# Inverse square roots split between GpSimd and VectorE in the group stage of a ViT block with routed experts

### What does this kernel compute?

```python
h = jnp.concatenate([cls_tok, tok_ref(x)], axis=1)            # 64 x 198 x 192
h = h + attn_ref(layernorm(h))
h = h + ffn_ref(layernorm(h))

def attn_ref(x):
    q, k, v = split(x @ in_proj_weight.T + in_proj_bias)      # 12 heads of 16
    attn = einsum(normalize(q), normalize(k)) * exp(min(logit_scale, log 100))
    return (softmax(attn) @ v * head_scale) @ out_w.T + out_b  # over the 64 images

def gate(x):
    scores = softmax(x @ gate_w.T); s = scores + gate_b
    # the best two of four groups of two experts, then the best two experts in them
    return weights, idx
```

### What does the change do?

The root's guess and the first two Newton rounds give way to a power of -0.5 on GpSimd; one Newton round stays on VectorE. The input of each root is made somewhat earlier, and other work stands between. ScalarE writes the key halves ahead of the query halves and does the gate's exponential after the first exponentials of the attention. The ranks compare the three tiles in one operation instead of tile by tile. Some semaphores are merged.

```diff
-            def rsqrt(y, v, w):
-                link(dve.tensor_scalar(y.bitcast(I32), v.bitcast(I32), -0.5, RSQRT_GUESS, ALU.mult, ALU.add))
-                for _ in range(NEWTON):
-                    link(dve.scalar_tensor_tensor(out=w, in0=y, scalar=-0.5, in1=y, op0=ALU.mult, op1=ALU.mult))
-                    link(dve.tensor_tensor(w, w, v, ALU.mult))
-                    link(dve.scalar_tensor_tensor(out=y, in0=w, scalar=1.5, in1=y, op0=ALU.add, op1=ALU.mult))
+            def newton(y, v, w, root):
+                dve.wait_ge(s_roots, root + 1)
+                link(dve.scalar_tensor_tensor(out=w, in0=y, scalar=-0.5, in1=y, op0=ALU.mult, op1=ALU.mult))
+                link(dve.tensor_tensor(w, w, v, ALU.mult))
+                link(dve.scalar_tensor_tensor(out=y, in0=w, scalar=1.5, in1=y, op0=ALU.add, op1=ALU.mult))
...
+            def row_root_of(g):
+                pool.wait_ge(s_roots_in, row_root(g) + 1)
+                pool.tensor_tensor(rstd2[:, :], veps2[:, :], neg_half[:, 0:1].broadcast_to([T, GT]), ALU.pow).then_inc(s_roots, 1)
+            def head_root_of(g):
+                pool.wait_ge(s_roots_in, head_root(g) + 1)
+                pool.tensor_tensor(rnorm[:, :, :].rearrange("p u h -> p (u h)"),
+                                   norm2[:, :, :].rearrange("p u h -> p (u h)"),
+                                   neg_half[:, 0:1].broadcast_to([T, GT * 2 * H]), ALU.pow).then_inc(s_roots, 1)
...
             for g in range(GROUPS):
+                if g + 2 < GROUPS:
+                    row_root_of(g + 2)
                 count(g)
                 if g + 2 < GROUPS:
+                    head_root_of(g + 2)
                     low_k(g + 2)
+                if g + 1 < GROUPS:
+                    expert_root_of(g + 1)
                 dispatch(g)
...
-                    for side, rows in enumerate((slice(0, 2), slice(0, 4, 2))):
+                    for side, rows in ((1, slice(0, 4, 2)), (0, slice(0, 2))):
...
                     input_high(i)
-                    gate(i)
                 exponentials(i + 1, 0)
                 if not first:
+                    gate(i)
                     shared_up(i, 0)
...
-                for r in range(GT):
-                    other = values[:, r, :][:, None, :].broadcast_to([T, n, n])
-                    own = values[:, r, :][:, :, None].broadcast_to([T, n, n])
-                    dve.tensor_tensor(cmp[:, r, :, :], other, own, ALU.is_gt)
-                    last = dve.tensor_tensor(eq[:, r, :, :], other, own, ALU.is_equal)
-                link(last)
+                other = values[:, :, None, :].broadcast_to([T, GT, n, n])
+                own = values[:, :, :, None].broadcast_to([T, GT, n, n])
+                dve.tensor_tensor(cmp, other, own, ALU.is_gt)
+                link(dve.tensor_tensor(eq, other, own, ALU.is_equal))
...
                 if not first:
                     input_low(i)
+                if front:
+                    row_variances(i + 2, par, loads)
+                if not first:
                     gate_logits(i)
                 if front:
-                    rows(i + 2, par, loads)
+                    rows(i + 2, par)
...
                 divide(i + 1)
+                if front:
+                    norms(i + 2)
+                    limited_norms(i + 2)
                 if not first:
                     read_counts(i)
                 if front:
-                    norms(i + 2)
                     scales(i + 2)
                     unit_qk(i + 2)
                     low_q(i + 2)
                 residual(i + 1, 1 - par, not first)
+                expert_variances(i + 1)
                 if not first:
                     place(i, par)
                 expert_rows(i + 1, 1 - par, landed)
```

More of the change, by code:

```diff
@@ L234, in vit_block @@
         rstd2 = sb("rstd2", [T, GT])
+        neg_half = sb("neg_half", [T, 1])
         half_y2 = sb("half_y2", [T, GT * 2 * H])
@@ L282, in vit_block @@
         s_const2 = sem("s_const2")
-        s_expand = sem("s_expand")
         s_setup2 = sem("s_setup2")
@@ L380, in vit_block @@
         s_stored = sem("s_stored")
-        s_dummy = sem("s_dummy")
+        s_roots_in = sem("s_roots_in")
+        s_roots = sem("s_roots")
         s_iotas = sem("s_iotas")
@@ L408, in vit_block, with row_root, head_root, expert_root @@
         s_add = [sem(f"s_add{n}") for n in range(RING)]
+        def row_root(g):
+            return 0 if g == 0 else 2 if g == 1 else 3 * g - 1
+        def head_root(g):
+            return 1 if g == 0 else 3 if g == 1 else 3 * g
+        def expert_root(g):
+            return 4 + 3 * g if g < GROUPS - 1 else 3 * GROUPS - 1
         def up_half(ps, n):
@@ L524, in _ @@
                 sp.dma_start(slots[k][DUMMY:SLOTS, :].rearrange("(r p) c -> p r c", p=T),
-                             pads_sb[:, EXPERTS:PADS, k:k + ROW]).then_inc(s_dummy, 16)
+                             pads_sb[:, EXPERTS:PADS, k:k + ROW]).then_inc(s_pads, 16)
             for i in range((GROUPS - 3) // 2):
@@ L533, in _ @@
             pads_of(sp, 0)
-            sp.wait_ge(s_dummy, 32)
             sp.wait_ge(s_tab, 1)
@@ L537, in _ @@
                 sp.wait_ge(s_scat[n], SCATTERED[n])
-            sp.wait_ge(s_pads, 32 * EXPERTS)
+            sp.wait_ge(s_pads, 32 * EXPERTS + 32)
             def load_rows(k, j, r):
@@ L572, in _ @@
             pe.wait_ge(s_const, CONST_LANDED)
-            pe.wait_ge(s_setup_v, 1)
+            pe.wait_ge(s_setup_v, 2)
             pe.wait_ge(s_setup_p, 4)
@@ L1166, in _ @@
             act.wait_ge(s_const, CONST_LANDED)
-            act.wait_ge(s_setup_v, 1)
+            act.wait_ge(s_setup_v, 2)
             act.wait_ge(s_setup_p, 4)
@@ L1521, in _ @@
                 .then_inc(s_setup_p, 1)
+            pool.memset(neg_half[:, :], -0.5)
             pool.memset(ones_sb[:, :], 1.0).then_inc(s_iotas, 1)
@@ L1534, in _ @@
             pool.wait_ge(s_iotas, 6)
-            pool.wait_ge(s_setup_v, 1)
+            pool.wait_ge(s_setup_v, 2)
             def split_w_up(n):
@@ L1582, in low_k @@
                 for u in range(GT):
-                    pool.wait_ge(s_hi2, g * (2 * GT) + (2 * u + 2))
+                    pool.wait_ge(s_hi2, g * (2 * GT) + (2 * u + 1))
                     pool.tensor_tensor(stack2[:, u, H:2 * H, 1:4:2, :],
@@ L1612, in dispatch, with expert_root_of @@
                             payload[:, par, u, k:k + ROW], None).then_inc(s_scat[par], 16)
+            def row_root_of(g):
[6 more added lines that the diff above has]
+                                   neg_half[:, 0:1].broadcast_to([T, GT * 2 * H]), ALU.pow).then_inc(s_roots, 1)
+            def expert_root_of(g):
+                pool.wait_ge(s_roots_in, expert_root(g) + 1)
+                pool.tensor_tensor(rstd2[:, :], veps2[:, :], neg_half[:, 0:1].broadcast_to([T, GT]), ALU.pow).then_inc(s_roots, 1)
+            row_root_of(0)
+            head_root_of(0)
             low_k(0)
@@ L1619, in _ @@
             pool.wait_ge(s_pads_made, 2)
+            row_root_of(1)
+            head_root_of(1)
             low_k(1)
+            expert_root_of(0)
             for g in range(GROUPS):
+                if g + 2 < GROUPS:
+                    row_root_of(g + 2)
                 count(g)
                 if g + 2 < GROUPS:
+                    head_root_of(g + 2)
                     low_k(g + 2)
+                if g + 1 < GROUPS:
+                    expert_root_of(g + 1)
                 dispatch(g)
@@ L1657, in _ @@
             dve.tensor_scalar(neg_ident[:, :], ident_sb[:, :], -1.0, None, ALU.mult)
-            dve.tensor_tensor(embed_add[:, :, :], embed_add[:, :, :], pos_sb[:, :, :], ALU.add).then_inc(s_expand, 1)
-            dve.wait_ge(s_expand, 1)
+            dve.tensor_tensor(embed_add[:, :, :], embed_add[:, :, :], pos_sb[:, :, :], ALU.add).then_inc(s_setup_v, 1)
+            dve.wait_ge(s_setup_v, 1)
             dve.wait_ge(s_setup_p, 4)
@@ L1866, in _, with variances @@
             assert base[0] + steps[0] == FIRST_STEPS + 0, steps[0]
-            def layer_norms(dst, src, landed, done):
+            def variances(src, landed):
                 for u in range(GT):
@@ L1879, in layer_norms, with normalized @@
                 link(last)
-                link(dve.tensor_tensor(veps2[:, :], mv2[:, :, 1], veps2[:, :], ALU.add))
-                rsqrt(rstd2[:, :], veps2[:, :], half_y2[:, 0:GT])
+                dve.tensor_tensor(veps2[:, :], mv2[:, :, 1], veps2[:, :], ALU.add).then_inc(s_roots_in, 1)
+            def normalized(dst, src, root, done):
+                newton(rstd2[:, :], veps2[:, :], half_y2[:, 0:GT], root)
                 for u in range(GT):
@@ L1884, in layer_norms, with row_variances, rows @@
                                       ALU.subtract, ALU.mult).then_inc(done, 1)
-            def rows(g, par, loads):
-                layer_norms(xn2, h_in[:, par, :, :], (s_h_in[par], loads * 32), s_xn2)
+            def row_variances(g, par, loads):
```

(41 more changed lines are left out.)

### What did one profiled run look like?

How to read it: one execution, slowest core, us unless ns; L and a number is a source line. 1 busy time by engine, 2 the same in 40 slices (tenths; PEclk the granted TensorE clock), 3 DMA queues, 4 the chain that set the end, 5 groups by cost and what they waited for, 6 DMA issues and landing times.

```text
span 3692.9 us, 85387 instructions
## 1 busy us (share of the span) xinstructions
PE 3101.5 (84%) x28231; PEld 2632.6 (71%) x28232; DVE 2485.8 (67%) x8313; ACT 1962.9 (53%) x5023; POOL 829.9 (22%) x804
## 2 busy tenths in 40 slices
PE   6798998998988988986888888888888888598994
PEld 5677777777777777774667676776676776488884
DVE  4666666666666666664777777777777777566662
ACT  2455555555555555553555555555555555266663
POOL 1100000000000000001122222222222222277785
PEclk8999999999999999997988888888888888699997
DMA  2111011010110110100100111101000010266667
GB/s 68 44 33 33 25 33 30 27 33 26 32 33 25 33 33 25 33 20 11 37 27 27 32 27 33 28 27 27 27 27 27 27 27 27 60 104 102 100 103 151
DMA packets 138873, 151.47 MB, mean 41 GB/s; under 512 B 19633, under 2 KB 122049, under 8 KB 138472
## 3 DMA queue, kind: packets, MB, share of 16 engines
q1 hardware_dynamic: 96904, 107.12, 10.8%
q0 software_dynamic: 40608, 40.93, 7.1%
q10 hardware_dynamic: 1152, 0.80, 0.1%
HBM read 85.03 MB, written 73.47 MB: 43 GB/s over the span
## 4 chain that ended last, share of the span: by engine, by line
PE 52%; DVE 28%; issue 9%; ACT 7%; POOL 1%; DVEq 1%; SPq 1%; DMA 0%; POOLq 0%; ACTq 0%
PE bank L599 7%; PE bank L1107 6%; DVE row_max L1785 5%; PE bank L819 4%; PE bank L697 3%; PE bank L979 3%; PE bank L703 3%; PE bank L625 3%; ACT work_r L1199 2%; PE bank L879 2%; PE bank L1126 2%; DVE work_r L1913 2%; PE bank L884 2%; PE bank L686 2%; PE bank L822 2%
## 5 line engine op out<-in xcount | busy, mean ns | idle before, releaser
L1217 ACT ACTIVATE work<-bank 99x396 f32<-99x396 f32 x768 | 347.0, 502 | 540.5 <-PE bank L703 539.5
L1785 DVE TENSOR_REDUCE row_max<-bank 99x2 bf16<-99x396 f32 x768 | 401.2, 564 | 112.1 <-PE bank L686 107.1
L1547 POOL TENSOR_TENSOR work_r<-work,work_r 99x384 fp32r<-99x384 f32 x128 | 110.0, 876 | 1462.8 <-ACT work_r L1199 1462.8
L1642 POOL DMA_INDIRECT acc<-work x216 | 337.9, 1564 | 110.5 <-ACT work L1490 55.3
L697 PE MATMUL bank<-work_r 128*99 128x396 f32 x768 | 318.3, 414 | 39.6 <-DVE row_max L1785 29.7
L686 PE MATMUL bank<-work_r 128*99 128x198 f32 x1536 | 262.6, 280 | 88.1 <-DVE row_max L1785 82.2
L844 PE MATMUL bank<-ident_sb,work_r 128*128 128x128 f32 x1188 | 236.7, 375 | 117.0 <-POOL work_r L1584 117.0
L844 PEld LDWEIGHTS bank<-ident_sb,work_r 128*128 128x128 f32 x1188 | 205.3, 200 | 150.6 <-ACT work_r L1314 112.6
L703 PEld LDWEIGHTS bank<-neg_ident,row_max 99*99 99x99 bf16 x3072 | 266.3, 127 | 42.7
L1350 ACT ACTIVATE work<-bank 64x256 f32<-64x256 f32 x594 | 227.3, 383 | 109.2 <-PE bank L896 97.3
L599 PE MATMUL bank<-work 128*99 128x192 f32 x1536 | 282.4, 335 | 1.2 <-ACT work L1175 1.2
(11 more groups left out here) (239 smaller groups left out, 7626.0 us busy)
## 6 DMA issues: line engine op xcount, KB each, us to landing
work<-in_x SPq DMA_DIRECT2D x64, 588.0 KB
work<-slots SPq DMA_DIRECT2D x216, 97.0 KB
h_dram<-work SPq DMA_DIRECT2D x64, 148.5 KB
work<-h_dram SPq DMA_DIRECT2D x198, 48.0 KB, 2.2
acc<-work SPq DMA_DIRECT2D x198, 48.0 KB
out<-acc SPq DMA_DIRECT2D x4, 2376.0 KB, 20.4
acc<-work POOLq DMA_INDIRECT x216, 3.6
slots<-work,slot_i POOLq DMA_INDIRECT x198
```

What stands on the lines that cost most here:

```text
L1217: act.activation(probs[:, pair_slot(u, p), b, :], bank[4 + b][0:B, 0:2 * SEQ], ACT.Exp)\
L1642: pool.indirect_dma_start(acc[:, :], bass.IndirectOffsetOnAxis(ap=xs[:, r, b, ROW - 1:ROW].bitcast(U32), axis=0), y_x[:, r, b, :], None, c ...
L1785: dve.tensor_reduce(row_max[:, u, b, 2 * p:2 * p + 2], bank[2 + b][0:B, 0:2 * SEQ].rearrange("p (e s) -> p e s", e=2), AX.X, ALU.max).then ...
```

### How fast was the old version?

| what | value |
|---|---|
| median of three runs | 3694.51 us (3689.23 to 3703.57) |
| profiled execution | 3694.71 us, span 3692.9 us |
| PE busy | 3101.5 us (84%) |
| VectorE (DVE) busy | 2485.8 us (67%) |
| ScalarE (ACT) busy | 1962.9 us (53%) |
| GpSimd (POOL) busy | 829.9 us (22%) |
| chain that ended last | PE 52%, DVE 28%, issue 9%, ACT 7%, POOL 1% |

### Did it help?

Run time went up by 7.8%.

The changed kernel took 3983.57 us (median of four runs, 3976.98 to 3987.4) against 3696.0 us before (the three runs above and a fourth): a ratio of 1.078, with a 95% interval of 1.076 to 1.0799. The prediction was 3630 us, 3575 to 3690 us. The span of the profiled execution is 3985.6 us.

What follows compares the result with a forecast made beforehand. VectorE was taken to set the group stage's pace from norms to head copies, PE waiting. Savings of 0.5, 1.4 and 0.4 us made 2.3 us a group, 76 us over 33 groups, 65 kept: 3630 us, range 3575 to 3690 us.

Steps and rivals of the forecast that it cites:

- head root: Inverse square root of 72 head norms on VectorE's path, 2.63 us; its power on GpSimd was to save 0.5 us.
- the price of the power: GpSimd's power, shown in no row: estimated 1.29 us for 72 elements, something over 0.19 us for 3.
- strongest case for a slower kernel: Power of 5 us for 72 elements: head root loses 3.2 us, kernel about 3740 us; chance of slower 0.09.
- small powers: GpSimd powers for the expert and row roots, the 3-element one something over 0.19 us; together to save 1.8 us.
- expert root: Inverse square root of the expert rows on VectorE, 2.02 us; its power hidden behind placement work, saving 1.4 us.
- row root: Root of the next group's rows, delaying the shared product; behind two logit operations, saving 0.4 us on average.
- keys' order: Keys' earlier start: VectorE's query halves wait a little longer, PE's transposes come earlier, mostly in slack; no size given.
- wider rank comparisons: Rank comparisons in the group stage, claimed to act mostly in slack; no size given.

### Why was the prediction wrong?

**The main cause: a power of -0.5 on GpSimd over 128x72 elements takes 11.86 us, and VectorE waits for 11.79 us of it.** It stands between the norms of a group and nearly everything that VectorE does next, so the head root (the inverse square root of the 72 head norms) takes 12.97 us in place of 2.87 us in each of 33 groups. With the head root alone put back on VectorE the changed kernel took 3663.23 us instead of 3983.57 us (0.9926 of the kernel before instead of 1.078). With the head root alone moved into the kernel before it took 4021.22 us, 331 us more than that kernel.

**The step that failed is the price of the power.** The prediction had no row of a power and took the 1.29 us of GpSimd's subtraction over 384 elements for it, so that the head root would save 0.5 us a group. That price was too low by a factor of nine, and the saving was a loss of 10.1 us. Elements of a subtraction say nothing about elements of a power: a product of the same 72 norms with the same constant took 0.31 us. The two sizes of power in the changed kernel put it, if the cost grows evenly, at (11.86 - 0.87) / (72 - 3) = 0.16 us for each further element of a partition, some fifty times the subtraction's 1.27 / 384 = 0.0033 us. The Trainium skill, page "GPSIMD Engine Reference", section 3.1 "Elementwise — side-by-side cycle accounting", gives 4497 ns for an addition of 2048 elements, by estimate 2.2 ns each. The subtraction here, at 3.3 ns with all its fixed cost, is of that order; the power is not.

**The prediction named this way out and priced it too low as well.** Its strongest case for a slower kernel was a power of 5 us and about 3740 us, with a chance of 0.09 for slower altogether. That chance, too, rested on a price for the one new operation that no row gave.

**The small powers gained what was forecast, though not by the prices that were forecast.** The roots of the expert rows and of the next group's rows were to save 1.8 us a group, 59 us. With the head root on VectorE and the query halves written first, as before the change, the kernel with the small powers has a ratio of 0.9793 and the one without 0.9976, which is 68 us, at a granted clock of 0.90 in both. The expert root's part is 1.41 us on the path (11.99 against 10.58 us from the scaling of the norms by the logit scale to the copies of the transposed heads), where 1.4 was forecast. Each of these powers takes 0.85 to 0.89 us, where something over 0.19 us was assumed; the placement of the slots hides the expert's, while the row root still waits 0.70 us for its own. With the key halves first the same powers save 130 us, and there the clock differs as well, 0.89 with them and 0.83 without; so the good agreement is in part luck of the pair that is compared.

**The keys' order does not act in slack.** The change has ScalarE write each tile's key half ahead of its query half. The prediction said that VectorE's query halves wait a little longer and PE's transposes come earlier, mostly in slack. PE's first transpose does come earlier, 3.12 us after the scaling by the logit in place of 3.21 us, but VectorE's own program sets when the head copies start, and its path lengthens by 0.81 us a group. The wait for ScalarE is the smaller part, about 0.17 us. The larger part is 0.64 us in the three low halves themselves, 3.77 us in place of 3.13 us: GpSimd gets its key halves earlier, and each of VectorE's low halves that starts after one of GpSimd's ends 0.41 us behind it, while one that starts ahead takes 0.55 us. With queries first one of three gets ahead in every group, with keys first none does. That the two engines hold each other up there is read from the traces; no run takes GpSimd's operation away.

In time the order costs 49 us with the small powers and 107 us without them, more than the path's 27 us. In the second pair the granted clock over 1800 to 3000 us goes from 0.90 to 0.83, and PE is busy for 3182.8 us with keys first and for 3064.9 us with queries first, for the same number of matmuls over the whole kernel. Full speed is 2.4 GHz and the other level 1.2 GHz, so a lower mean is more time at the second. The mean matmul of the shared up-projection's high half is 369 ns with queries first and 459 ns with keys first there. With the small powers the clock goes only from 0.90 to 0.89. Why it falls so much more without them stays open: in that pair the idle gap of PE ahead of the transposes is 3.04 us in the slower kernel and 3.15 us in the faster, so the longer gap is not the slower kernel's.

**The wider rank comparisons** are where the prediction put them, in slack. The ranks of the experts take 1.83 us after (2446.88 to 2448.71) and 2.25 us before (2409.80 to 2412.05), and behind them VectorE waits 3.19 us for PE after and 2.34 us before. That is read from the traces; they were not run alone. Together with the earlier variances, the later exponential of the gate and the merged semaphores they leave a ratio of 0.9976, with all roots on VectorE and queries first.

### What carries over to other kernels?

An operation that moves to another engine has to be priced on that engine, by that operation and that size; if no row has it, one measurement of it alone comes before the change. A hand-off is cheap when other work stands between, and a slow helper can be hidden: the same power gains at 3 elements behind a microsecond of placement and ruins the kernel at 72 with nothing behind it. A change of order on one engine also changes what runs side by side on two others: here VectorE lost more to GpSimd's earlier start than to its own later input.

### What did the runs show of the hardware that was not expected?

GpSimd's power costs 0.85 us for 3 elements a partition and 11.86 us for 72, while a product over the same 72 takes 0.31 us. VectorE's low half of 128x384 elements takes 0.55 us when it starts ahead of GpSimd's operation of the same form, and 1.19 to 1.37 us when it starts after it, ending 0.41 us behind it. A lengthening of the path by 0.81 us a group, through the order of two copies on ScalarE, went in one kernel with a drop of TensorE's mean granted clock from 0.90 to 0.83 and a loss of 107 us, four times what the path explains.
